# Shorter trailing sums, a feed-forward for batch 0 placed five tiles earlier, and three front-end steps moved

### What does this kernel compute?

```python
# 1. features of every token -> h (LayerNorm, 64 hidden units, GELU)
h = _L0_tok_ref(x, itok_BS_0_511, ...)
# 2. selective scan, N = 16 states for each of the 192 channels
x = _layernorm(h)
delta = soft_clamp(rmsnorm(softplus(x @ W_dt @ W_dtp + b_dt)) * rms_scale)
A_bar = (1 + 0.5 * delta * A) / (1 - 0.5 * delta * A)
Bx = sqrt(delta) * B_sel / (1 - 0.5 * delta * A) * 0.5 * (x + x_prev)
all_h = scan over time of (h[t] = A_bar[t] * h[t-1] + Bx[t])
h = h + sum_n(C_sel * all_h) + D_param * x
# 3. quantized feed-forward, 768 hidden units, integers of -8 to 7
xq = round(clip(_layernorm(h) / mean(alpha_a1), -8, 7))
x1 = gelu((xq @ wq1.T) * alpha_w1 * mean(alpha_a1) + b1)
hq = round(clip(x1 / mean(alpha_a2), -8, 7))
h = h + (hq @ wq2.T) * alpha_w2 * mean(alpha_a2) + b2
```

### Which lines change?

- `add_up` trails by 8 tiles up to tile 9, then 7, 6 and, from tile 18 on, 5. From batch 1's first tile on it is issued behind `weigh`, before only in one tile.
- Batch 0's h1, its LayerNorm, quantization and up products are issued earlier: h1 at k=7 (was 8), the turned copies at 13 (was 16), the six up products at 14 to 19 (were 17 to 23), the first half's rounding at 19 and 20 (was 21 and 22). Its second half is rounded before batch 1's h1, no longer after its statistics.
- Batch 0's down products come before batch 1's quantized input, in the place of 12 of the 48 `keep_clock` matmuls, and use two banks.
- ScalarE's copies of the turned log-deltas are issued at tiles 6, 8 and 10 (were 13, 15 and 17); TensorE's transposes stay at 12, 14 and 16. Both halves of `add_neighbours_last` are issued at PE's tile 0 (were 1 and 3), and ScalarE's second `copy_xsum` moves behind `clamp_last`.
- The second half of the up product's contraction is padded with zeros from 64 to 128 rows.

```diff
@@ -73,7 +73,7 @@
     TG = D // DH
     TILES = GROUPS * TG
     VR, WR, AR, ER, CR = 3, 4, 12, 12, 4
-    AHEAD, SUM_LAG = (12, 9), 8
+    AHEAD = 12, 9
     LO, HI = 0.0001, 10.0
     MID, HALF = (HI + LO) / 2.0, (HI - LO) / 2.0
@@ -130,7 +130,7 @@
         wraw_hi = sb("wraw_hi", [DH, FF])
         inv_w1_row = sb("inv_w1_row", [P, FF])
         wq1_lo = sb("wq1_lo", [P, FF], bf16)
-        wq1_hi = sb("wq1_hi", [DH, FF], bf16)
+        wq1_hi = sb("wq1_hi", [P, FF], bf16)
         w2raw = sb("w2raw", [P, FC, D])
         aw2_row = sb("aw2_row", [P, D])
         raw2_row = sb("raw2_row", [P, D])
@@ -361,13 +361,17 @@
             return e_ps[:, 0:TG, half * S // 2:(half + 1) * S // 2].rearrange("p q (j a d) -> p q j a d", j=JB // 2, a=2)[:, :, :, a]
+        def down_bank(half):
+
+            return v_ps[:, TG - 1, :] if half else side
+
         def up_bank(c):
             return pre[1][:, 1, :] if c % 2 else side
         W_ALL_BY_POOL = (1, 2, 3)
         W_AHEAD = 3
-        W_BY_ACT_AT = {1: 5, 5: 6, 9: 7, 16: 8, 19: 9, 22: 10, 25: 11, 28: 12, 31: 13, 34: 14, 37: 15}
+        W_BY_ACT_AT = {1: 5, 5: 6, 9: 7, 16: 8, 19: 9, 22: 10, 25: 11, 28: 12, 31: 13, 33: 14, 34: 15}
         def by_act(group):
@@ -415,17 +419,24 @@
             return e_ps[:, 2 + half, :].bitcast(bf16)[:, 0:S].rearrange("p (a t) -> p a t", a=2)
-        MAKE_H1_AT, STATISTICS_AT, SHIFT_H1_AT, QUANT_H1_AT, ROUND_H1_AT, XQ_AT = 8, (9, 10), 11, 14, 14, 16
-        UP_AT, SCALE_AT = (17, 18, 20, 21, 22, 23), (20, 23)
-        QUANT_AT, ROUND_AT = 21, 22
+        MAKE_H1_AT, SHIFT_H1_AT, QUANT_H1_AT, XQ_AT = 7, 11, 11, 13
+        UP_AT, SCALE_AT = (14, 15, 16, 17, 18, 19), (16, 19)
+        QUANT_AT, ROUND_AT = 19, 20
+
+        def lag(tile):
+
+            return 8 if tile < 10 else 7 if tile < 14 else 6 if tile < 18 else 5
+
+        SUM_AT = {at: [tile for tile in range(BATCH * TILES) if tile + lag(tile) == at] for at in range(BATCH * TILES)}
         FRONT_AT = {("act", -7): (("sum_squares", 1),),
-                    ("act", -3): (("copy_xsum", 0), ("copy_xsum", 1), ("clamp_last", 1)),
+                    ("act", -3): (("copy_xsum", 0), ("clamp_last", 1)),
+                    ("act", -1): (("copy_xsum", 1),),
                     ("act", 0): (("load_logarithms", 1), ("log_delta_last", 1), ("square_root", 1), ("load_gelu", 1)),
-                    ("act", 13): (("copy_lndT", 0),),
-                    ("act", 15): (("copy_lndT", 1),),
-                    ("act", 17): (("copy_lndT", 2),),
+                    ("act", 6): (("copy_lndT", 0),),
+                    ("act", 8): (("copy_lndT", 1),),
+                    ("act", 10): (("copy_lndT", 2),),
                     ("act", 20): (("weigh_start", 0),),
                     ("act", 26): (("weigh_start", 1),),
                     ("dve", 0): (("softplus", 1), ("sum_bc_last", 1), ("weigh_soft", 1)),
@@ -433,8 +444,7 @@
                     ("pe", 14): (("turn_lnd_last", 1),),
                     ("pe", 16): (("turn_lnd_last", 2),),
                     ("pe", 24): (("add_start", 0),),
-                    ("pe", 1): (("add_neighbours_last", 0),),
-                    ("pe", 3): (("add_neighbours_last", 1),),
+                    ("pe", 0): (("add_neighbours_last", 0), ("add_neighbours_last", 1)),
                     ("pe", 38): (("add_start", 1),)}
         block = ctx.enter_context(nc.Block())
@@ -601,7 +611,7 @@
                     pool.wait_ge(scanned, tile + 1)
                     pool.tensor_tensor(e[:, tile % ER, :], e[:, tile % ER, :], c_wide[:, group % CR, :],
                                        ALU.mult).then_inc(weighed_by_pool, 1)
-                    if tile == (GROUPS + 3) * TG:
+                    if tile == (GROUPS + 2) * TG + 1:
                         rstd_of_h1()
             def rstd_of_h1():
@@ -882,7 +892,6 @@
                     build_w(W_BY_ACT_AT[tile])
                 if k == SHIFT_H1_AT:
                     shift_h1()
-                if k == ROUND_H1_AT:
                     round_h1()
                 if k == XQ_AT:
                     copy_xqT()
@@ -893,6 +902,7 @@
                 if k == ROUND_AT:
                     round_up(0)
+            round_up(1)
             load_logarithms(LAST)
             for half in range(2):
                 part = slice(half * JB // 2, (half + 1) * JB // 2)
@@ -903,7 +913,6 @@
                 act.wait_ge(rstd3_done, 3 + 3 * half + 2)
                 nc.scalar.mul(rstd3[:, part], rstd3[:, part], inv_a1[:, 0:1]).then_inc(rstd3_done, 1)
             load_gelu(LAST)
-            round_up(1)
             for pair in range(PAIRS):
                 if pair < 2:
                     half = pair
@@ -938,6 +947,8 @@
                 blank(hidT[b][H:H + 1, :], 1.0)
                 blank(bcdtT[b][XR:XR + 1, :], 1.0)
             nc.vector.memset(minus_half[:, :], -0.5).then_inc(k_step, 1)
+            nc.vector.memset(wq1_hi[DH:P, :], 0.0)
+            nc.vector.memset(xqT[DH:P, 1, :], 0.0)
             dve.wait_ge(k_var, 48)
@@ -1177,7 +1188,7 @@
                 link(nc.vector.tensor_scalar(raw[part], raw[part], QP, QN, ALU.min, ALU.max))
             def round_weight(part):
-                quantized = (wq1_lo[:, :], wq1_hi[:, :], wq2[:, :, :])[part]
+                quantized = (wq1_lo[:, :], wq1_hi[0:DH, :], wq2[:, :, :])[part]
                 nc.vector.tensor_scalar(quantized, raw[part], MAGIC, MAGIC, ALU.add, ALU.subtract).then_inc(k_ffn, 1)
@@ -1246,7 +1257,7 @@
             def scale_first(half):
                 dve.wait_ge(down_mm, half + 1)
-                nc.vector.tensor_tensor(y[0][:, 2 * half:2 * half + 2, :], side[:, 0:2 * D].rearrange("p (j d) -> p j d", j=2),
+                nc.vector.tensor_tensor(y[0][:, 2 * half:2 * half + 2, :], down_bank(half)[:, 0:2 * D].rearrange("p (j d) -> p j d", j=2),
                                         down_scale[:, :].unsqueeze(1).broadcast_to([P, 2, D]), ALU.mult).then_inc(scaled, 1)
             for tile in range(BATCH * TILES):
@@ -1262,13 +1273,14 @@
                 if k == MAKE_H1_AT:
                     make_h1(0, 0)
                     make_h1(0, 1)
-                if k in STATISTICS_AT:
-                    statistics_of_h1(STATISTICS_AT.index(k))
+                    for half in range(2):
+                        statistics_of_h1(half)
                 if k == QUANT_H1_AT:
                     quantize_h1()
                 if k == QUANT_AT:
                     quantize_up(0)
+            quantize_up(1)
             make_h1(LAST, 0)
             make_h1(LAST, 1)
             for half in range(2):
@@ -1280,7 +1292,6 @@
                 for j in of_half(half):
                     last = nc.vector.bn_aggr(mv3[:, j, :], stat3[:, j, :])
                 last.then_inc(stat3_done, 1)
-            quantize_up(1)
             dve.wait_ge(xqT_mm, 1)
             for half in range(2):
                 part = slice(2 * half, 2 * half + 2)
@@ -1550,7 +1561,7 @@
             def up_matmul(dst, c, tokens):
                 nc.tensor.matmul(dst, wq1_lo[:, c * P:(c + 1) * P], xqT[:, 0, tokens], start=True, stop=False)
-                return nc.tensor.matmul(dst, wq1_hi[:, c * P:(c + 1) * P], xqT[0:DH, 1, tokens], start=False, stop=True)
+                return nc.tensor.matmul(dst, wq1_hi[:, c * P:(c + 1) * P], xqT[:, 1, tokens], start=False, stop=True)
             def up_first(c):
                 if c == 0:
@@ -1564,7 +1575,7 @@
             def up_pair(pair):
                 half, p = divmod(pair, PAIRS // 2)
                 pe.wait_ge(xqT_done, 2 + half)
-                if pair == VR:
+                if pair == VR - 1:
                     pe.wait_ge(scaled, 2)
                 if pair > VR:
                     pe.wait_ge(up_done, FC + pair - VR)
@@ -1590,10 +1601,9 @@
             def down_first(half):
                 pe.wait_ge(hq_done, FC)
                 pe.wait_ge(up_done, FC)
-                after(pe, scaled, half)
                 for j in (2 * half, 2 * half + 1):
                     for c in range(FC):
-                        last = nc.tensor.matmul(side[:, (j % 2) * D:(j % 2 + 1) * D], hq[:, c, j * P:(j + 1) * P],
+                        last = nc.tensor.matmul(down_bank(half)[:, (j % 2) * D:(j % 2 + 1) * D], hq[:, c, j * P:(j + 1) * P],
                                                 wq2[:, c, :], start=(c == 0), stop=(c == FC - 1))
                 last.then_inc(down_mm, 1)
@@ -1601,30 +1611,32 @@
                 weigh(tile)
             for tile in range(BATCH * TILES):
                 k = tile - LAST * TILES
-                if tile >= SUM_LAG and k != MAKE_H1_AT:
-                    add_up(tile - SUM_LAG)
+                if k < 0:
+                    for other in SUM_AT[tile]:
+                        add_up(other)
                 if tile + VR < BATCH * TILES:
                     weigh(tile + VR)
-                if k == MAKE_H1_AT:
-                    add_up(tile - SUM_LAG)
+                if k >= 0:
```

(14 more changed lines are left out.)

### Where does the old version spend its time?

The page is one execution under the profiler, slowest core; times in us unless marked ns, Lnnn a source line. Parts: engine busy times, 40 slices in busy tenths (PEclk is TensorE's granted clock), DMA queues, the critical chain, the costliest instruction groups (busy, mean ns, idle before and its releaser), DMA issues.

```text
span 180.6 us, 2904 instructions; the slowest of 8 cores (173.5 to 180.6 us)
## 1 busy us (share of the span) xinstructions
PE 150.0 (83%) x1015; PEld 120.4 (67%) x1015; DVE 131.4 (73%) x272; ACT 109.3 (61%) x220; POOL 99.4 (55%) x96
## 2 busy tenths in 40 slices
PE   7878794998993899763599999889599999798891
PEld 3547492486592789662599999878497678436281
DVE  6536669999969979297058989999987088801983
ACT  2001621497799539999749999915714495952450
POOL 6780006011069999999728999639996245102200
PEclk9999999999999699999659999999999999955558
DMA  1535780044000012211002111110100000000202
GB/s 25 124 36 146 148 143 4 6 117 116 11 0 2 0 60 64 58 56 60 0 5 57 58 61 61 58 56 6 60 0 0 4 0 2 0 0 1 90 0 87
DMA packets 8019, 8.05 MB, mean 45 GB/s; under 512 B 2802, under 2 KB 5348, under 8 KB 8004
## 3 DMA queue, kind: packets, MB, share of 16 engines
q1 hardware_dynamic: 7460, 7.82, 16.0%
q0 software_dynamic: 256, 0.03, 0.8%
q10 hardware_dynamic: 288, 0.01, 0.1%
HBM read 7.00 MB, written 0.85 MB: 43 GB/s over the span
## 4 chain that ended last, share of the span: by engine, by line
PE 49%; ACT 23%; DVE 17%; issue 6%; POOL 3%; DVEq 0%; POOLq 0%; ACTq 0%
PE banks L1497 14%; PE banks L1519 8%; ACT abar L809 7%; PE banks L1338 4%; ACT w L818 3%; PE banks L1553 3%; PE banks L1552 3%; DVE e L1200 3%; PE banks L1596 2%; ACT L683 2%; PE banks L1357 2%; POOL rstd L547 2%; PE banks L1584 2%; PE banks L1527 1%; PE banks L1333 1%
## 5 line engine op out<-in xcount | busy, mean ns | idle before, releaser
L1497 PE MATMUL banks<-bidiag,w 128*128 128x129 f32 (+1 forms) x384 | 52.7, 285 | 9.7 <-DVE e L1200 4.2
L1497 PEld LDWEIGHTS banks<-bidiag,w 128*128 128x128 f32 x384 | 48.8, 200 | 11.6 <-DVE e L1200 3.9
L602 POOL TENSOR_TENSOR e<-e,c_wide 128x512 f32<-128x512 f32 x32 | 40.7, 1290 | 15.4 <-DVE e L1200 15.3
L1200 DVE TENSOR_TENSOR_SCAN e<-banks,abar 128x512 f32<-128x512 f32 x32 | 38.9, 1215 | 14.1 <-PE banks L1497 9.4
L386 POOL TENSOR_TENSOR w<-s,bc 128x768 f32<-128x768 f32 x18 | 27.2, 1523 | 10.1 <-DVE w L380 10.1
L1519 PE MATMUL banks<-ident,e 128*128 128x128 f32 x192 | 29.1, 281 | 0.5 <-DVE lnd L1220 0.5
L1519 PEld LDWEIGHTS banks<-ident,e 128*128 128x128 f32 x192 | 22.7, 144 | 2.6 <-issue 1.4
L1200 DVE TENSOR_TENSOR_SCAN banks<-banks,abar 128x512 f32<-128x512 f32 x16 | 19.4, 1214 | 2.4 <-PE banks L1497 2.2
L818 ACT ACTIVATE w<-s,bc 128x192 f32<-128x192 f32 x48 | 17.8, 443 | 0.0
L545 POOL TENSOR_SCALAR rstd<-mv 128x4 f32<-128x4 f32 x4 | 0.8, 194 | 24.7 <-DVE mv L963 13.3
L809 ACT ACTIVATE abar<-xT_lo,abias 128x512 f32<-128x512 f32 x16 | 11.4, 712 | 0.1
(11 more groups left out here) (225 smaller groups left out, 263.0 us busy)
## 6 DMA issues: line engine op xcount, KB each, us to landing
c_wide<-c_rows SPq DMA_DIRECT2D x32, 128.0 KB, 2.9
out_h<-xn SPq DMA_DIRECT2D x4, 192.0 KB, 2.1
w2raw<-in_ffn_w2T SPq DMA_DIRECT2D x1, 576.0 KB, 9.5
e<-in_var_ids SPq DMA_DIRECT2D x2, 256.0 KB
wraw_lo<-in_ffn_w1T SPq DMA_DIRECT2D x1, 384.0 KB, 3.6
aa_row<-in_alpha_a SPq DMA_DIRECT2D x1, 384.0 KB, 9.1
wraw_hi<-in_ffn_w1T SPq DMA_DIRECT2D x1, 192.0 KB, 4.3
feat<-in_tok_table,tok_sb POOLq DMA_INDIRECT x8
```

The source lines that it names most:

```text
L602: pool.tensor_tensor(e[:, tile % ER, :], e[:, tile % ER, :], c_wide[:, group % CR, :], ALU.mult).then_inc(weighed_by_pool, 1)
L1200: nc.vector.tensor_tensor_scan(e[:, tile % ER, :] if r < TG - 1 else v_bank(tile), v_bank(tile), abar[:, tile % AR, :], 0.0, ALU.add, ALU. ...
L1497: last = nc.tensor.matmul(v_bank(tile)[:, j * P:j * P + cols], w[:, group % WR, j, r].rearrange("p a d -> p (a d)"), bidiag[:, 0:cols], st ...
```

### How long did it take before?

| | |
|---|---|
| median of 3 runs | 183.31 us (182.82 to 185.53) |
| the profiled execution | 182.45 us, with a span of 180.6 us on its slowest core |
| spans of the 8 cores | 173.5 to 180.6 us |
| busy: PE, DVE, ACT, POOL | 83%, 73%, 61%, 55% |

### What happened to the run time?

The edit saved 9.8% of the run time.

The changed kernel took 164.83 us (median of 4 runs, 164.74 to 167.69), against 183.06 us for the kernel before beside it: a ratio of 0.9017, with a 95% interval of 0.899 to 0.9043. In the profiled execution the slowest core's span fell from 180.6 to 163.1 us; the eight spans are 159.1 to 163.1 us.

The account below looks back on a forecast made before the run. The tile loop was taken as bound by the recurrence between VectorE's scans and TensorE, with batch 1's six-pair chain behind it; savings of 12 + 7 = 19 us, less 2 for new stalls, gave 166 us, range 161.5 to 171.

Parts of the forecast that it names:

- new stalls: Allowance of 2 us taken off the summed gain, the likeliest being TensorE's stand at batch 1's first tile sum.
- The copies of the turned log-deltas: Front end: ScalarE's copy at tile 6 is ready about when the transpose ends, ending VectorE's 7.14 us wait; 6.5 us gained.
- The tail: Behind the loop: fewer trailing sums, rounding moved away, down products out of batch 1's pairs; 7 us gained.
- moving batch 0's down products out of batch 1's pairs: Behind the loop: down products and bank handovers leave the pairs, so nearly all of ScalarE's 5.79 us wait goes.
- rounding batch 0's second half ahead of batch 1's h1: Behind the loop: the 1.19 us rounding leaves the stretch between batch 1's statistics and quantized input; 1 us net.
- The neighbour sums: Front end: ScalarE's 2.9 us stand goes, shrinking the 3.21 us wait, but tile 4's weights come 1.4 us later; 1.5 us net.
- Batch 0's feed-forward: Batch 0's hidden units: the 5.16 us wait ends three tiles after the third up product; about 4 us gained.
- TensorE at batch 1's first sum: Likeliest new stall: the sum issued at k=5 needs h1 made at k=7, so TensorE stands about 4 us.
- The shorter trail of the sums: Behind the loop: five tiles of sums stand instead of eight and free the last weighting 0.5 us sooner.

### Why the prediction held in its total, and where its steps failed

The forecast was 166 us (161.5 to 171); measured were 164.83 us, against 183.06 us for the kernel before. The main cause of the gain is that VectorE and, behind the last scan, ScalarE no longer stood behind work that was issued too late or in the way: VectorE's busy time is unchanged (131.4 and 132.0 us), while its waits of 3.21, 7.14 and 5.16 us became 0.51, 0.35 and 2.14 us. The largest single part is the place of ScalarE's three copies of the turned log-deltas; with them alone put back the kernel took 173.35 us. About a third of the gain is TensorE's clock, which fell behind such waits (an estimate from two cores): in one and the same execution of the kernel before, the stretch behind the first scan took 126.5 us on the slowest core and 119.2 us on the one with the highest granted clock; in the changed kernel it takes 106.0 us.

The two totals are close in part by luck: the forecast took 1.5 us for a part that gave 3.9 us and 7 us for the one that gave 8.7 us, and 2 us (4 less 2 for new stalls) for one that gave 0.7 us. Stages are given here from the start of one tile's scan to that of another, as medians of the eight cores; the tail is what lies behind the start of the last scan, 47.

- **The copies of the turned log-deltas: right.** The forecast counted 6.5 us for issuing ScalarE's copies seven tiles earlier, since TensorE stood 5.21 us for them and VectorE 7.14 us, and then ran at a lowered clock. The stage from scan 12 to scan 18 became 6.8 us shorter, and with the copies alone put back it returned from 8.35 to 15.1 us. On the one core of the kernel before that kept full clock there it took 13.4 us, so 1.7 us of this part are clock. The first copy was not ready when its transposes ended: it began 2.1 us later, but TensorE had other work meanwhile and did not stand for it.
- **The tail: the size was about right (7 us forecast, 8.7 us measured), the step was wrong.** The forecast gave 5.8 us to moving batch 0's down products out of batch 1's pairs, the whole of ScalarE's wait, and nothing to TensorE's clock. With the products alone put back the tail grew by 3.2 us. The wait of 5.79 us had been read on a core whose tail ran at a granted clock of 0.73; on a core of the same execution at 1.00 it was 3.04 us, and the tail took 29.4 us instead of 33.7. So in the tail 4.3 us of the gain are TensorE's clock, 3.2 us the place of the products, 0.9 us the zero padding of the up product, which the forecast left out, and 0.25 us the shorter trail of the sums; these make 8.65 us. That leaves next to nothing for rounding batch 0's second half ahead of batch 1's h1, to which the forecast gave 1 us; no run put it back alone. The cores with full clock in the tail had paid 1.7 us to a lowered clock just ahead of it, so from scan 40 to the end the clock makes 2.6 us and not 4.3.
- **The neighbour sums: mis-sized, 1.5 us forecast, 3.9 us measured.** The forecast charged 1.4 us for holding up tile 4's input. There was no such price: TensorE stood 2.6 us there anyway, waiting for scan 1, and both sums now run in that wait; scan 4 starts 7.8 us behind scan 0 in both kernels. With the sums and ScalarE's copies of them alone put back, scans 0 to 12 took 22.4 us again against 18.5, and 20.7 us on a core at full clock. So 2.2 us were the wait and 1.7 us the clock, which the forecast left out here.
- **Batch 0's feed-forward: mis-sized, 4 us forecast.** VectorE's wait of 5.16 us at tile 45 became 2.14 us at tile 43, and scans 40 to 47 became 3.1 us shorter (the zero padding alone is worth 0.7 us there); but scans 24 to 40 became 2.4 us longer, so 0.7 us are left. With the feed-forward put back these stages took 1.7 us more.
- **The new stalls: the allowance of 2 us was about right, the place was wrong.** The forecast named TensorE at batch 1's first sum, about 4 us. It stood 2.46 us there, and VectorE lost only 0.35 us to it. The larger stall was VectorE's 2.66 us for ScalarE's shifted h1: GpSimd took up the statistics 3.1 us after they were ready and worked 2.3 us on them, and ScalarE, behind weights and decays of its own, began another 1.1 us later. On one core it began at once, and VectorE still waited 2.27 us; the next scan started no sooner than on the others.
- **The shorter trail of the sums: worth next to nothing.** The forecast gave it 0.5 us. With 8 tiles throughout the kernel took 164.71 us; the wait for the sums at h1 (2.82 us) took the place of most of the wait for ScalarE.

Behind scan 0 the slowest profiled core took 126.5 us before and 106.0 us after, 20.5 us less; it reached scan 0 at 54.2 us before and at 57.0 us after, so its span fell by 17.5 us. That first stretch varies by over 5 us between cores and executions, and no part of the change is shown to have moved it. What brought the tail's clock back stays open: neither the products put back alone nor the padding taken out alone brought a tail of 33.7 us. More than one part may have to be put back for that; the two together were not tried.

### What carries over to other kernels?

Where several engines run in-order lists, look for a short step that many others wait for and that stands behind long work that nobody needs yet; moving three copies of 0.57 us earned 6.8 us, 1.7 us of it by the clock that no longer fell. Before charging a moved step with its length, see whether its engine is idle where it lands. And read the size of a wait on cores at both levels of the granted clock before giving it all to one cause: here one wait was 5.79 us on one core and 3.04 us on another.

### What did the runs show of the hardware?

- TensorE's granted clock after waits differs between cores that run the same program: the kernel before took 33.8 us for its tail at a mean granted clock of 0.73 on its slowest core and 29.4 us at 1.00 on another, and the 12 down products of a half took 2.08 us on the one and 1.15 us on the other. After a stand of 5.21 us the granted clock was 0.50 and four transposes took 1.09 us in place of 0.60: the lower of the two levels, 1.2 and 2.4 GHz. On another core the stand was 3.53 us, the clock stayed up, and they took 0.63 us. The Trainium skill, TensorE: Matmul & The Clock Gate, "What's actually happening", says that the slow level is the default and activity releases it; these rows agree.
- With 64 rows of weights, behind a matmul of 128 rows, the load starts 0.32 us after the end of the load ahead where that matmul has 512 columns, and 0.12 us where it has 256. With 128 rows it starts together with the matmul in flight. Padding with zeros to 128 rows took 0.7 us off scans 40 to 47 and 0.9 us off the tail. The Trainium skill, TensorE: Matmul & The Clock Gate, "Step-by-step: what each phase is for", says that weight loads are pulled ahead of matmuls in flight when their row groups do not conflict or when they go to the background buffer, and that the row count does not matter for a load's timing. The lengths of the loads, 0.09 and 0.10 us, agree; when a load may start did depend on its rows here, and no run shows which of the two conditions failed.
- The stretch ahead of the first scan, which the experiments did not touch but for two fills, ended between 52.8 and 58.4 us, while the stages behind it repeated within a few tenths on most cores.
